# Three reorderings in a three-layer GRU graph network: an early operation of ScalarE, three of VectorE, and the last item's element-wise work

## What was changed

In step 3 ScalarE makes the high part of group 3's nodes directly after the normalised tile, ahead of the high part of item (1,1)'s state. In the same step VectorE makes group 4's mean and variance after the fresh part of item (1,2), no longer ahead of it, and the first two statistics of group 5 after group 3's copies. For the last item, GpSimd's half of kept goes to VectorE, which now makes all 512 columns at once and writes them to PSUM (ps_turn); x is added in one operation, tanh is one operation that writes the PSUM bank ps_r0, fresh is one operation in that bank, and only the result and its store stay in halves.

```diff
--- before.py
+++ after.py
@@ -181,7 +181,7 @@
         s_zero, s_ident, s_ident16, s_idle, s_half, s_scale, s_bias = (
             sem("s_zero"), sem("s_ident"), sem("s_ident16"), sem("s_idle"), sem("s_half"), sem("s_scale"),
             sem("s_bias"))
-        s_top, s_kept_last = sem("s_top"), sem("s_kept_last")
+        s_top = sem("s_top")
         s_prod, s_rows, s_wturn, s_whi, s_wlo = (
             [sem(f"{n}{g}") for g in range(GATES)] for n in ("s_prod", "s_rows", "s_wturn", "s_whi", "s_wlo"))
 
@@ -573,10 +573,9 @@
                 act.wait_ge(s_pn, n + 1)
                 bank = ps_n[n % 2]
 
-                for cols in [slice(0, N)] if n < ITEMS - 1 else [half_of(0), half_of(1)]:
-                    to = bank if n < ITEMS - 1 else r_sb
-                    act.activation(to[:, cols], bank[:, cols], ACT.Tanh,
-                                   bias=bias_ih[:, NN:NN + 1], scale=back_scale[:, NN:NN + 1]).then_inc(s_tanh, 1)
+                to = bank if n < ITEMS - 1 else ps_r[(n - 1) % 2]
+                act.activation(to[:, :], bank[:, :], ACT.Tanh,
+                               bias=bias_ih[:, NN:NN + 1], scale=back_scale[:, NN:NN + 1]).then_inc(s_tanh, 1)
 
             def u_hi(it):
                 n = AT[it]
@@ -607,6 +606,7 @@
                 for g in at_step(NORM_B, m):
                     if NORM_A[g] < m and g == 3:
                         normalise(g, (2, 3))
+                        nodes0_hi(g)
                 if b2 is not None and b2[0] < LAYERS:
                     state_hi(b2)
                 for what in at_step(TURN, m):
@@ -618,7 +618,8 @@
                 for g in at_step(NORM_A, m):
                     normalise(g, (0, 1) if NORM_B[g] > m else range(GPG))
                 for g in at_step(NODES0_HI, m):
-                    nodes0_hi(g)
+                    if g != 3:
+                        nodes0_hi(g)
                 if b1 is not None:
                     gate_n(b1)
                 if it is not None:
@@ -773,42 +774,36 @@
                                       ALU.subtract).then_inc(s_state, 1)
 
 
+
             def last_kept():
                 n = ITEMS - 1
                 g = GROUPS - 1
-                cols = half_of(1)
                 dve.wait_ge(s_z, n + 1)
-                dve.tensor_tensor(kept[:, n % 2, cols], z_sb[:, n % 2, cols], state[:, LAYERS - 1, g % SLOTS, cols],
-                                  ALU.mult).then_inc(s_kept_last, 1)
-
-            def last_with_x(half):
+                dve.tensor_tensor(ps_turn[:, :], z_sb[:, n % 2, :], state[:, LAYERS - 1, g % SLOTS, :],
+                                  ALU.mult).then_inc(s_kept, 1)
+
+            def last_with_x():
+                g = GROUPS - 1
+                dve.wait_ge(s_kept, ITEMS)
+                dve.wait_ge(s_xt[g % SLOTS], (g // SLOTS + 1) * 16)
+                dve.scalar_tensor_tensor(out=kept[:, (ITEMS - 1) % 2, :], in0=ps_turn[:, :], scalar=1.0 / H_SCALE,
+                                         in1=x_turned[:, g % SLOTS, :], op0=ALU.mult, op1=ALU.add).then_inc(s_with_x, 1)
+
+            def last_fresh():
                 n = ITEMS - 1
-                g = GROUPS - 1
-                cols = half_of(half)
-                if half == 1:
-                    dve.wait_ge(s_kept_last, 1)
-                else:
-                    dve.wait_ge(s_kept, n + 1)
-                dve.wait_ge(s_xt[g % SLOTS], (g // SLOTS + 1) * 16)
-                t = kept[:, n % 2, cols]
-                dve.scalar_tensor_tensor(out=t, in0=t, scalar=1.0 / H_SCALE, in1=x_turned[:, g % SLOTS, cols],
-                                         op0=ALU.mult, op1=ALU.add).then_inc(s_with_x, 1)
-
-            def last_fresh(half):
-                n = ITEMS - 1
-                cols = half_of(half)
-                dve.wait_ge(s_tanh, n + 1 + half)
-                dve.scalar_tensor_tensor(out=r_sb[:, cols], in0=z_sb[:, n % 2, cols], scalar=1.0, in1=r_sb[:, cols],
+                t = ps_r[(n - 1) % 2][:, :]
+                dve.wait_ge(s_tanh, n + 1)
+                dve.scalar_tensor_tensor(out=t, in0=z_sb[:, n % 2, :], scalar=1.0, in1=t,
                                          op0=ALU.subtract, op1=ALU.mult).then_inc(s_fresh, 1)
 
             def last_result(half):
                 n = ITEMS - 1
                 g = GROUPS - 1
                 cols = half_of(half)
-                dve.wait_ge(s_fresh, n + 1 + half)
-                dve.wait_ge(s_with_x, g + 2)
+                dve.wait_ge(s_fresh, n + 1)
+                dve.wait_ge(s_with_x, g + 1)
                 dve.wait_ge(s_store[g % SLOTS], g // SLOTS * 16)
-                dve.tensor_tensor(result[:, g % SLOTS, cols], kept[:, n % 2, cols], r_sb[:, cols],
+                dve.tensor_tensor(result[:, g % SLOTS, cols], kept[:, n % 2, cols], ps_r[(n - 1) % 2][:, cols],
                                   ALU.subtract).then_inc(s_state, 1)
 
             def with_x(it):
@@ -839,6 +834,11 @@
                 wait_before(dve, s_landed[k % SLOTS], k // SLOTS * GPG * 16)
                 dve.transpose(flipped[:, k % SLOTS, :].rearrange("p (i a s) -> p i a s", i=GPG, s=Q),
                               src.rearrange("p (a s i) -> p i a s", i=GPG, s=Q)).then_inc(s_flip, 1)
+
+            def first_statistics(m):
+                for g in at_step(STATS_A, m):
+                    if STATS_B[g] > m:
+                        norm_stats(g, range(2))
 
             def step(m, back):
                 it, b1, b2, _ = back
@@ -862,11 +862,10 @@
                     norm_moments(g)
                     if NODES0_LO[3] == m:
                         nodes0_lo(3)
-                    if g in TURNED_FIRST:
+                    elif g in TURNED_FIRST:
                         mean_and_variance(g)
-                for g in at_step(STATS_A, m):
-                    if STATS_B[g] > m:
-                        norm_stats(g, range(2))
+                if NODES0_LO[3] != m:
+                    first_statistics(m)
                 for g in at_step(ADJACENCY, m):
                     if g > 1:
                         adjacency(g)
@@ -881,25 +880,30 @@
                         parts0(g)
                 if b1 == ORDER[-1]:
                     last_kept()
-                    last_with_x(1)
-                    last_with_x(0)
+                    last_with_x()
                 elif b1 is not None and b1[0] == LAYERS:
                     with_x(b1)
                 for what in at_step(TURN, m):
                     if what in COPY_FIRST:
                         turned_nodes(what)
                 if b1 == ORDER[-1]:
+                    last_fresh()
                     for half in range(2):
-                        last_fresh(half)
                         last_result(half)
                 elif b1 is not None:
                     fresh_part(b1)
                 for what in at_step(TURN, m):
                     if what in SOON and what not in COPY_FIRST:
                         turned_nodes(what)
+                if NODES0_LO[3] == m:
+                    for g in at_step(STATS_B, m):
+                        mean_and_variance(g)
                 for g in at_step(TURN0, m):
                     if g not in TURN0_EARLY:
                         parts0(g)
+                if NODES0_LO[3] == m:
+
+                    first_statistics(m)
 
             setup()
             norm_stats(0, range(GPG))
@@ -978,8 +982,7 @@
                     pool.wait_ge(s_state0, g + 1)
                 pool.wait_ge(s_z, n + 1)
                 wait_before(pool, s_state, n - 1)
-                cols = slice(0, N) if it != ORDER[-1] else half_of(0)
-                pool.tensor_tensor(kept[:, n % 2, cols], z_sb[:, n % 2, cols], state[:, layer - 1, g % SLOTS, cols],
+                pool.tensor_tensor(kept[:, n % 2, :], z_sb[:, n % 2, :], state[:, layer - 1, g % SLOTS, :],
                                    ALU.mult).then_inc(s_kept, 1)
 
             def state_lo(it):
@@ -990,7 +993,7 @@
 
             def step(m, back):
                 _, b1, b2, _ = back
-                if b1 is not None:
+                if b1 is not None and b1 != ORDER[-1]:
                     kept_part(b1)
                 if b2 is not None and b2[0] < LAYERS:
                     state_lo(b2)
```

## The computation

```python
def _gru_cell(inp, h, w_ih, w_hh, b_ih, b_hh):
    gi = inp @ w_ih.T + b_ih
    gh = h @ w_hh.T + b_hh
    i_r, i_z, i_n = jnp.split(gi, 3, axis=-1)
    h_r, h_z, h_n = jnp.split(gh, 3, axis=-1)
    r = sigmoid(i_r + h_r)
    z = sigmoid(i_z + h_z)
    n = tanh(i_n + r * h_n)
    return (1.0 - z) * n + z * h

h = maximum(layernorm(x), 0.0)                 # x: (64, 128, 128) f32
A = (adj != 0)                                 # adj: (64, 128, 128) int32
for i in range(3):
    m = einsum('bnd,de->bne', h, weight[i])
    aggr = einsum('bst,bsd->btd', A, m)
    h = _gru_cell(aggr, h, w_ih, w_hh, b_ih, b_hh)
out = x + h
```

## The kernel as it stood

| what | value |
|---|---|
| median of 3 runs (lowest, highest) | 243.83 us (243.09, 243.88) |
| the profiled execution, its own time | 242.84 us |
| its span in the profile | 241.0 us |
| TensorE matmul busy | 230.8 us (96%) |
| VectorE, ScalarE, GpSimd busy | 201.9, 194.1, 160.8 us |
| TensorE granted clock, all 40 slices | 9 tenths or more |
| step 3: last ps_z matmul of item (2,0) | 31.45 us, 0.38 us long |
| step 3: tanh of item (1,2), ScalarE L578 | 30.94 us, 0.73 us long |
| step 3: mean and variance of group 4, VectorE L719, L720 | 32.22 and 32.29 us, 0.16 us each |
| step 3: first two statistics of group 5, VectorE L703 | 32.36 us, 0.47 us |
| step 3: fresh part of item (1,2), VectorE L756 | 32.76 us, 0.67 us |
| step 3: group 3's two copies, VectorE L736 | 33.34 us, 0.74 us |
| step 4: hidden products of item (1,3) begin on TensorE | 33.81 us |
| last item: kept half 0 on GpSimd, L982 | 235.65 us, 0.96 us |
| last item: tanh in two halves, ScalarE L578 | 236.01 us, 1.02 us in all |

### Its profile

One profiled execution on the slowest core, in us unless ns is written; L12 is line 12 of the kernel. 1 busy time (PEld: TensorE's weight loads), 2 busy tenths in 40 slices (PEclk: granted clock), 3 DMA queues, 4 the chain that ended last, 5 costly groups with the idle time before them and its releaser, 6 DMA issues. The chain is left out here.

```text
span 241.0 us, 4679 instructions
## 1 busy us (share of the span) xinstructions
PE 230.8 (96%) x1487; PEld 120.7 (50%) x1487; DVE 201.9 (84%) x425; ACT 194.1 (81%) x328; POOL 160.8 (67%) x173
## 2 busy tenths in 40 slices
PE   7799989999999999999999999999999999999981
PEld 3445545554454555454454555454554555554530
DVE  2999998888989989797979899797969678585786
ACT  2698888999899898889899898889876776776662
POOL 1857778797977958686868869676648265344521
PEclk9999999999999999999999999999999999999999
DMA  6945230206776655466557456545456643301012
GB/s 227 337 150 166 93 132 3 88 6 157 232 130 199 103 178 113 91 198 107 155 90 212 72 156 153 149 100 80 131 87 174 90 131 43 133 3 44 3 45 87
DMA packets 64936, 29.21 MB, mean 121 GB/s; under 512 B 47888, under 2 KB 53904, under 8 KB 64912
## 3 DMA queue, kind: packets, MB, share of 16 engines
q1 hardware_dynamic: 64624, 28.32, 46.7%
q10 hardware_dynamic: 288, 0.59, 0.8%
HBM read 18.94 MB, written 9.96 MB: 120 GB/s over the span
## 5 line engine op out<-in xcount | busy, mean ns | idle before, releaser
L982 POOL TENSOR_TENSOR kept<-z_sb,state 128x512 f32<-128x512 f32 (+1 forms) x48 | 60.7, 1265 | 58.0 <-ACT z_sb L561 50.6
L578 ACT ACTIVATE ps_n<-ps_n,w_hid_sb,back_scale 128x512 f32<-128x512 f32 x47 | 35.2, 750 | 31.2 <-PE ps_n L454 31.1
L756 DVE SCALAR_TENSOR_TENSOR ps_n<-z_sb,ps_n 128x512 f32<-128x512 f32 x47 | 32.3, 688 | 25.5 <-ACT ps_n L578 25.4
L561 ACT ACTIVATE z_sb<-ps_z,gate_bias,back_scale 128x512 f32<-128x512 f32 x48 | 37.3, 778 | 1.4 <-PE ps_z L360 1.4
L988 POOL TENSOR_TENSOR parts<-state,parts 128x512 f16<-128x512 f32 x32 | 37.3, 1166 | 1.4 <-ACT parts L590 1.4
L568 ACT ACTIVATE r_sb<-ps_r,gate_bias,back_scale 128x512 f32<-128x512 f32 x48 | 37.0, 772 | 0.2 <-PE ps_r L360 0.2
L749 DVE SCALAR_TENSOR_TENSOR ps_n<-ps_n,bhn_scaled,r_sb 128x512 f32<-128x512 f32 x48 | 36.0, 750 | 0.0
L742 DVE SCALAR_TENSOR_TENSOR u<-ps_u,u 128x512 f16<-128x512 f32 x48 | 32.6, 679 | 0.1
L543 ACT ACTIVATE normed<-x_all,shift,inv_std 128x128 f32<-128x128 f32 x64 | 27.8, 501 | 4.9 <-POOL shift L959 4.9
L584 ACT ACTIVATE u<-ps_u 128x512 f16<-128x512 f32 x48 | 28.9, 602 | 1.9 <-PE ps_u L401 1.8
L400 PE MATMUL ps_u<-adj_one,nodes 128*128 128x128 f16 x192 | 26.6, 219 | 0.0
(11 more groups left out here) (113 smaller groups left out, 540.6 us busy)
## 6 DMA issues: line engine op xcount, KB each, us to landing
bounce<-flipped SPq DMA_DIRECT2D x88, 64.0 KB, 2.9
x_all<-in_x_n SPq DMA_DIRECT2D x16, 256.0 KB, 3.6
adj_int<-in_adj SPq DMA_DIRECT2D x16, 256.0 KB, 4.0
x_turned<-in_x_f SPq DMA_DIRECT2D x16, 256.0 KB, 3.5
out_h<-result SPq DMA_DIRECT2D x15, 256.0 KB, 3.1
parts<-bounce SPq DMA_DIRECT2D x11, 256.0 KB, 2.8
nodes<-bounce SPq DMA_DIRECT2D x11, 256.0 KB, 2.8
w_in_sb<-in_w_in ACTq DMA_DIRECT2D x1, 384.0 KB, 4.2
```

Source lines behind the costliest of these rows:

```text
L561: act.activation(z_sb[:, n % 2, :], ps_z[n % 2][:, :], ACT.Sigmoid, bias=gate_bias[:, Z:Z + 1], scale=back_scale[:, Z:Z + 1]).then_inc(s_z, 1)
L578: act.activation(to[:, cols], bank[:, cols], ACT.Tanh, bias=bias_ih[:, NN:NN + 1], scale=back_scale[:, NN:NN + 1]).then_inc(s_tanh, 1)
L756: dve.scalar_tensor_tensor(out=ps_n[n % 2][:, :], in0=z_sb[:, n % 2, :], scalar=1.0, in1=ps_n[n % 2][:, :], op0=ALU.subtract, op1=ALU.mult ...
L982: pool.tensor_tensor(kept[:, n % 2, cols], z_sb[:, n % 2, cols], state[:, layer - 1, g % SLOTS, cols], ALU.mult).then_inc(s_kept, 1)
```

## Forecast, written ahead of the run

The prediction took TensorE (busy 96%) to bound the kernel. Step 3's 0.35 us and the tail's 0.25 us sum to 0.6 us, so 243.83 - 0.6 = 243.2 us, range 242.5 to 243.9.

## Measured

The kernel needs nearly the same time, 0.31% less.

| | before | after |
|---|---|---|
| median of 7 runs | 243.63 us | 242.55 us |
| lowest to highest | 242.93 to 243.88 us | 242.37 to 242.90 us |
| profiled execution, its own time | 242.84 us | 242.90 us |
| its span | 241.0 us | 241.0 us |
| TensorE matmul busy | 230.8 us | 231.5 us |

The ratio of the times, after to before, is 0.9969, 95% interval 0.9957 to 0.9981: about 0.75 us less. The medians lie 1.08 us apart, but in later, larger sets of runs the unchanged kernel had medians of 243.17 us (33 runs) and 243.24 us (23 runs), so that difference is read as too large.

The account below looks back on a forecast made before the run.

Parts of the forecast that it names:

- TensorE's stall of 0.7 us: Step 3, before TensorE turns group 3: the wait for VectorE's low part, claimed to go when that part starts earlier.
- the copies and the hidden products of item (1,3): Step 3, behind VectorE's fresh part, mean and variance: both claimed to come 0.5 to 0.6 us earlier.
- VectorE as a whole: VectorE's work from step 3 on: claimed to gain about 0.5 us, not all of it lasting.
- the mean and variance: Group 4's, on VectorE in step 3: claimed to take 0.15 us behind the fresh part, ahead of the copies.
- GpSimd's chain: GpSimd's work up to step 5: claimed to get only about 0.35 us earlier, with group 4's variance 0.1 to 0.2 later.
- The slack of 0.15 us: Step 5, TensorE's turn at 42.44 of GpSimd's low part ending at 42.39: claimed to have only 0.15 us of slack.
- The term of 0.35 us: The lasting gain taken for the step 3 part of the change, limited by GpSimd's chain: 0.35 us.
- the closer stores: Tail: the last two stores follow each other more closely, claimed to cost perhaps 0.05 us.
- the sum of 0.25: Tail: VectorE's end 0.3 us earlier, less 0.05 for the stores, taken as 0.25 us gained.
- The total of 0.6 us: Whole kernel: 0.35 us from step 3 and 0.25 us from the tail, together 0.6 us off.

## Looking back

### Why the prediction was nearly right in size and incomplete in its reason

The main cause: the change takes away a hold of VectorE behind GpSimd's 1.16 us operation in step 3, and keeps a second one from arising in its place. The first is that of group 3's low part (1.23 us before, 0.69 after). The second would fall on group 4's mean: with ScalarE's order changed alone, the mean took 1.14 us in place of 0.16, and the kernel took 243.30 us against 243.17. With VectorE's order changed alone, the low part was held as before (1.23 us), GpSimd got group 4's variance 0.6 us later, and the kernel took 243.19 us against 243.17. With both orders changed and the old tail it took 242.80 us, ratio 0.9979, 0.5 us less. The tail alone gave 243.08 us, ratio 0.9992, 0.2 us less, with an interval that reaches one. The sum, 0.7 us, agrees with the ratio of the whole change, 0.9969 (0.9957 to 0.9981), or 0.75 us.

How much of it lasts is set by GpSimd. Where TensorE turns the state of item (2,0) in step 5, it starts 0.05 to 0.06 us behind the end of GpSimd's low part of that state in every kernel that was run, the kernel before included, and it gains there only what GpSimd gains.

Point by point:

- The prediction said that the low part, begun 0.3 us earlier and ahead of GpSimd's operation, would take 0.7 to 0.9 us and that TensorE's stall of 0.7 us ahead of the turn would go. Right: 0.69 us, and the turn came 0.77 us earlier.
- It put the copies and the hidden products of item (1,3) 0.5 to 0.6 us earlier. Measured: the hidden products 0.67 us.
- It gave VectorE as a whole 0.5 us. Measured: the state of item (1,2), the next work behind copies and statistics, starts 5.68 us behind the second aggregation matmul of item (2,0), from which both traces are read, in place of 5.97: 0.3 us. VectorE now stands idle for 0.54 us at the tanh, and the fresh part starts 0.17 us later than foreseen.
- It gave the mean and variance 0.15 us behind the fresh part, which is what they took there, but it named nothing that they would cost ahead of it, and so saw in VectorE's new order nothing but a shift. This step was incomplete. From the prediction's own steps, the early high part alone would have seemed to bring most of the gain, and it brought none. The mean moved alone, with ScalarE's order, brought it (242.95 us against 243.24, ratio 0.9985); once it was away, the place of the statistics was of no account. The mean placed ahead of the low part did better still (242.58 us against 243.24, ratio 0.9972).
- It said that GpSimd's chain would keep only 0.35 us of it in step 5. The mechanism was right: in the kernel after, TensorE waits 0.45 us there for GpSimd, and item (2,0)'s low part ends 0.2 us earlier than before. The slack of 0.15 us that it read at this place was none: TensorE's turn started 0.37 us behind the matmul ahead of it, where its neighbours start 0.22 us apart, so it already waited about 0.15 us. The term of 0.35 us was too large there, as group 4's variance let GpSimd start 0.3 us later, not 0.1 to 0.2; with the mean and variance ahead of the low part, where GpSimd started 0.23 us earlier than with both orders, the turn came 0.25 us earlier too. That step 3 was worth 0.33 us at the last item in the two traces all the same, close to the forecast, came by a way that the prediction did not have, so that the size of this term was in part luck: in step 7 of the kernel before, TensorE waited about 0.2 us for GpSimd once more, and this wait is gone in the kernel after. The gain rose there from 0.19 to 0.43 us, and was 0.33 us from step 8 on. In the kernel before:

```profile
48.99 0.45 PEld L462 LDWEIGHTS ps_turn<-ident,parts 128*128 128x128 f16 x8 [0.23 <-POOL parts L988]
```

  and in the kernel after:

```profile
49.00 0.49 PEld L462 LDWEIGHTS ps_turn<-ident,parts 128*128 128x128 f16 x8
```

- For the tail it took VectorE's end 0.3 us earlier, of which the closer stores would take 0.05. Measured 0.39 and about 0.2: the sum of 0.25 was near the 0.2 that the tail alone gave, but only because both terms were too small by about as much.
- The total of 0.6 us stands between the 0.54 us of the two traces and the 0.75 us of the times, inside their interval (0.46 to 1.05 us). The forecast time of 243.2 us was above the measured 242.55 also because its base, 243.83, was the median of three runs of a kernel whose runs lie between 242.93 and 243.88; the same kernel later had a median of 243.17.

What stays open: for step 3 the ratio of the times gives 0.5 us. The trace of the kernel with both orders and the old tail gives 0.37 us at the last item (206.74 us in place of 207.11 behind the same matmul), and the medians, 242.80 and 243.17 us, lie 0.37 us apart too. Both are within the interval of the ratio (0.9969 to 0.9988 is 0.3 to 0.75 us). Why 2.4 us in place of 2.2 pass from VectorE's end to the end of the span is shown in part only: the last two stores are issued 0.4 us apart in place of 0.8, and the issue of one of them took 0.44 us in place of 0.33. That the one causes the other, as the prediction had it, was not tested.

### What to carry to other kernels

When an operation is moved out from behind another engine's long operation, look at what takes its place there: a hold that is avoided by one instruction can fall whole on the next, however small that is. The instruction to leave beside GpSimd is one that the trace shows at its usual length there (here the statistics and the fresh part); a tiny tensor_scalar on SBUF tiles like the mean belongs in front of the long one or behind it. Where another engine waits for its result, in front was the better place here (242.58 us against 242.95). And judge a reordering of two engines as one change: here each half alone measured nothing.

### What the runs showed of the hardware that was not expected

A VectorE instruction of 128 x 4 elements, from SBUF to SBUF, took 1.14 us when it started 0.04 us behind a GpSimd instruction of 1.16 us, and 0.16 to 0.17 us in the other kernels. Group 3's low part, with both inputs in SBUF, shows the same in the kernel before: GpSimd's operation stood from 30.59 to 31.75,

```profile
30.59 1.16 POOL L988 TENSOR_TENSOR parts<-state,parts 128x512 f16<-128x512 f32 x1 [0.89 <-ACT parts L590]
```

and the low part, begun at 31.07, ended at 32.30, 0.55 us behind it. The two statistics (0.48 us) and the fresh part, one of whose inputs is in PSUM (0.68 to 0.70 us), kept their usual length beside it.

The Trainium skill, page "SBUF — State Buffer", section "Who interferes with whom", states that VectorE and GpSimd share a port pair which is locked exclusively: a VectorE instruction in a two-port mode, which a tensor_scalar can enter, and a GpSimd instruction block each other for the whole instruction. It also states that a VectorE instruction with two SBUF inputs contends with a GpSimd instruction that reads SBUF. This case's traces agree in the times: the mean is a tensor_scalar and took 1.14 us, the low part has two SBUF inputs and took 1.23 us. In which mode the mean ran, no trace here shows. The section also states that the order of issue decides who blocks; that agrees with the low part at 0.69 us once it started first.

In the other direction GpSimd lost less than the overlap. With the mean and variance ahead of the low part, GpSimd's operation started at 31.59 while the low part ran until 31.96, and took 1.39 us in place of 1.16: 0.23 us longer at an overlap of 0.37 us. In the kernel after, with an overlap of 0.12 us, it kept its 1.16.
